# Four causal masks in one block, and another order of the Q, K and V weights, in an attention and expert kernel

**Profile.** How to read it: one execution, slowest core, us unless ns; L and a number is a source line. 1 busy time by engine, 2 the same in 40 slices (tenths; PEclk the granted TensorE clock), 3 DMA queues, 4 the chain that set the end, 5 groups by cost and what they waited for, 6 DMA issues and landing times.

```text
span 2386.5 us, 32861 instructions; the slowest of 8 cores (2369.5 to 2386.5 us)
## 1 busy us (share of the span) xinstructions
PE 1918.9 (80%) x12448; PEld 1136.7 (48%) x12448; DVE 634.6 (27%) x1606; ACT 495.9 (21%) x1140; POOL 165.0 (7%) x193
## 2 busy tenths in 40 slices
PE   3999998446657486785955388999999999999998
PEld 2677775212223232332422264555555666666663
DVE  2322330544332323313133121222222222222220
ACT  1333333101102020110200131222222222222220
POOL 1111110110100000000000100000000000000000
PEclk9999999668788787887987688999999999999999
DMA  8222121321221212102011992111101111111110
GB/s 158 65 81 80 55 81 54 93 84 48 81 62 45 62 44 62 45 23 62 23 45 27 180 166 57 45 45 45 30 29 40 45 45 45 45 37 45 45 36 36
DMA packets 41163, 142.80 MB, mean 60 GB/s; under 512 B 4114, under 2 KB 4114, under 8 KB 37938
## 3 DMA queue, kind: packets, MB, share of 16 engines
q0 software_dynamic: 25552, 73.42, 13.3%
q1 hardware_dynamic: 15458, 67.28, 9.3%
HBM read 113.44 MB, written 50.33 MB: 69 GB/s over the span
## 4 chain that ended last, share of the span: by engine, by line
PE 75%; DVE 11%; issue 5%; DMA 4%; ACT 2%; another core or an unknown queue 1%; DVEq 1%; POOL 0%; ACTq 0%; SPq 0%; POOLq 0%
PE ph L949 20%; PE psc L588 10%; PE pout L858 9%; PE pout L860 9%; PE pqk L394 8%; PE pctx L639 6%; PE pctx L641 6%; PE pv L355 5%; DMA wqkv<-wvT 2%; DMA arena<-w1s 2%; DVE x2b L662 2%; DVE stt L665 2%; DVE maskg L543 2%; DVE xr L666 2%
## 5 line engine op out<-in xcount | busy, mean ns | idle before, releaser
L949 PE MATMUL ph<-ln2Tg,arena 128*128 128x256 bf16 x4096 | 490.5, 285 | 41.6 <-DMA arena<-w1s 38.4
L949 PEld LDWEIGHTS ph<-ln2Tg,arena 128*128 128x128 bf16 x4096 | 387.8, 102 | 146.2 <-issue 48.3
L639 PE MATMUL pctx<-arena,probsT 128*128 128x512 bf16 x528 | 223.8, 424 | 282.0 <-DVE probsT L609 282.0
L969 ACT ACTIVATE hT<-ph,b_s 128x256 bf16<-128x256 f32 x512 | 242.4, 473 | 761.1 <-PE ph L949 761.0
L858 PE MATMUL pout<-arena,hT 128*128 128x512 bf16 x1024 | 389.5, 380 | 8.3 <-DMA b_s<-b 8.3
L860 PE MATMUL pout<-arena,hT 128*128 128x512 bf16 x1024 | 389.3, 380 | 0.0
L588 PE MATMUL psc<-qbuf,arena 128*128 128x512 bf16 x1152 | 266.2, 395 | 33.7 <-ACT probsT L601 26.5
L978 DVE TENSOR_TENSOR hT<-hT,gbc 128x256 bf16<-128x256 bf16 x512 | 149.7, 292 | 379.5 <-ACT hT L969 379.5
L394 PE MATMUL pqk<-xlnT,wqkv 128*128 128x256 bf16 x2048 | 232.0, 275 | 16.5 <-ACT qstage L412 12.0
L639 PEld LDWEIGHTS pctx<-arena,probsT 128*128 128x128 bf16 x528 | 56.6, 107 | 360.8 <-issue 313.5
L641 PE MATMUL pctx<-arena,probsT 128*128 128x512 bf16 x528 | 227.6, 431 | 0.0
(11 more groups left out here) (95 smaller groups left out, 1063.5 us busy)
## 6 DMA issues: line engine op xcount, KB each, us to landing
xbuf<-x SPq DMA_DIRECT2D x32, 512.0 KB, 4.9
xr<-x SPq DMA_DIRECT2D x32, 512.0 KB, 4.2
x_scr<-x2b POOLq DMA_DIRECT2D x32, 512.0 KB, 4.9
x2g<-x_scr SPq DMA_DIRECT2D x16, 1024.0 KB, 8.0
out<-outsb POOLq DMA_DIRECT2D x32, 512.0 KB, 2.9
qt_scr<-qstage POOLq DMA_DIRECT2D x16, 512.0 KB, 3.8
qbuf<-qt_scr SPq DMA_DIRECT2D x8, 1024.0 KB, 7.8
ln2t_scr<-ln2Ts POOLq DMA_DIRECT2D x32, 256.0 KB, 3.5
```

Source lines behind the costliest of these rows:

```text
L639: pe.matmul(pctx[:, 0:512], lhs, arena[:, base:base + 512], start=st, stop=sp)
L949: mm = pe.matmul(ph[hc % 2][:, 0:256], arena[:, kd * 4096 + hc * 128: kd * 4096 + hc * 128 + 128], ln2Tg[:, gc % 2, kd, :], start=(kd == 0 ...
L969: s.activation(hT[:, gc % 2, hc, :], ph[hc % 2][:, 0:256], AF.Gelu, bias=b1s[:, hc:hc + 1]))
```

**Starting point.**

| | before |
|---|---|
| measured times | 2378.66 and 2448.63 us (median 2413.64) |
| profiled execution, its own time | 2388.01 us |
| its span | 2386.5 us |
| TensorE busy | 1918.9 us, 80% |
| VectorE busy | 634.6 us, 27% |
| A2, stretch 412 to 700 us: TensorE busy, granted clock | 154.3 us, 0.74 |
| A2, stretch 700 to 1309 us: TensorE busy, granted clock | 423.9 us, 0.84 |
| stretch 1400 to 2386 us (experts): TensorE busy, granted clock | 937.0 us, 0.96 |
| first Q burst, wait for the Q weights | 4.5 us |
| first V burst, wait for the V weights, until 62.1 us | 3.3 us |

**Computes.**

```python
x = x + attn(layernorm(x), Wq, Wk, Wv)      # causal, one head, dk = 1024, N = 4096
x = x + ffn(layernorm(x), ...)              # 8 experts of 512, top-2 gates, gelu
# attn: scores = q @ k.T / 32; mask above the diagonal; softmax; @ v
# ffn:  gates = softmax of the two largest of (cosine score + route score)
#       out = sum over e of gates[e] * (gelu(x @ w1[e] + b1[e]) @ w2[e] + b2[e])
```

**Patch.** Three things are changed. The Q, K and V weight loads are issued in the order K, V, Q; the K and V loads and the first loads of x no longer wait for the setup's last result `cw`. In each group of A1 the K units run before the Q units, and the waits on `qstage` and its spill are moved accordingly. In A2 the four mask multiplies of a group are emitted together, ahead of its first PV tile, instead of one ahead of each tile.

```diff
             def a1_gpsimd(g):
-                g.wait_ge(sVe.h, V["cw"])
-                for i, wh in enumerate([wqT_h, wkT_h, wvT_h]):
+                for i, wh in [(1, wkT_h), (2, wvT_h)]:
                     V["wqkv%d" % i] = sWt[i].inc(g.dma_start(
                         out=wqkv[:, i, :, :],
                         in_=wh.rearrange("(kd p) m -> p kd m", p=128)), 16)
+                g.wait_ge(sVe.h, V["cw"])
+                V["wqkv0"] = sWt[0].inc(g.dma_start(
+                    out=wqkv[:, 0, :, :],
+                    in_=wqT_h.rearrange("(kd p) m -> p kd m", p=128)), 16)
...
                 def a1_sync_t(sync, t=t):
-                    if t == 0:
-                        sync.wait_ge(sVe.h, V["cw"])
...
                 def a1_gp_g(gp, g=g):
-                    gp.wait_ge(sAc.h, qk_ev[(g, 7)])
+                    gp.wait_ge(sAc.h, qk_ev[(g, 15)])
...
                 for u in range(16):
-                    proj, m = u // 8, u % 8
+                    proj, m = 1 - u // 8, u % 8
...
-                        if u == 0 and g >= 1:
+                        if u == 8 and g >= 1:
                             s.wait_ge(sSp.h, qspill[g - 1])
...
-                def emit_a2_mask(j, g2=g2):
-                    def a2_ve_mask(v, j=j, g2=g2):
+                def a2_ve_mask(v, g2=g2):
+                    for j in range(4 * g2, 4 * g2 + 4):
                         off = (j - 4 * g2) * 128
                         v.wait_ge(sAc.h, V["exp_%d_%d" % (g2, j)])
                         mask_done[j] = sVe.inc(v.tensor_tensor(
                             probsT[:, j, off:off + 128],
                             probsT[:, j, off:off + 128],
                             cmask[:], ALU.mult))
-                    blk.vector(a2_ve_mask)
+                blk.vector(a2_ve_mask)
 
                 for tl in range(4):
                     t = 4 * g2 + tl
-                    emit_a2_mask(t)
```

**Predicted.** The prediction took TensorE in the attention stage to be bound by waits for masks behind VectorE's chain; 158 us for the masks plus 5 us for the start, 163 us off 2388, gave 2225 us, between 2185 and 2262.

**After the run.** The kernel now needs 8.8% less time.

The changed kernel is faster: the ratio of its time to that of the kernel before is 0.9117, with a 95% interval of 0.9059 to 0.9174. Its profiled execution took 2178.10 us, against 2388.01 us. Both kernels also have executions in which the cores of one die are granted a lower clock and the time is longer; these stay out of the ratio, but they lift the plain medians (2187.35 us of 11 executions, and 2437.26 us of 10 before).

The account below looks back on a forecast made before the run.

Parts of the forecast that it names:

- the start: Start of the kernel: K and V weights issued about 10 us earlier, Q last; counted as 5 us saved.
- the main cause: Attention stage: PV waits 12.0 us per tile for a mask behind VectorE's chain; masks ahead leave 1.6 us, saving 158 us.
- The floor: Attention tiles: VectorE's chain and the wait for an x2 store let no cycle take less than 15.75 us.
- The other side of the sum: Attention tiles: a cycle of n steps takes 14.4 + 0.47n us before, against the larger of 15.75 and 1.6 + 0.47n after.
- The low clock after a wait: PV tiles: n steps take about 0.47n + 2.4 us, the 2.4 being the low clock after each gap.
- The way to a slower kernel: Stretch from 700 to 1309 us: clock granted 0.55 instead of 0.84 adds 224 us, about 2449 us; slower 0.01.

**Why the time fell by 210 us and not by 163.**

The forecast was 2225 us, between 2185 and 2262 us: 158 us off for the masks and 5 us for the start. The profiled 2178.10 us lies 7 us below that range; the plain median of 2187.35 us lies just inside it, which is luck, since the ratio of 0.9117 on the profiled 2388.01 us gives 2177 us. The direction and the main cause were right; the gain forecast was too small.

PV below is the product of probabilities and V, done in tiles of 128 queries; a tile with n steps has n times three matmuls. A cycle runs from VectorE's first operation on one finished tile to that on the next. Four tiles make a group, so there are 24 cycles inside the groups.

**The main cause was right.** VectorE works off its list in order, and the mask that a PV tile needs stood behind the whole chain of the tile before. The prediction said that TensorE would then wait 1.6 us instead of 12.0 us. Behind a long tile it does, and a tile of 30 steps has a cycle of 15.93 us instead of 28.55. The waits for masks (282.0 us in 24 waits) are gone; what came in their place, for the context eviction, is 2.3 us on average, since VectorE is late in the short tiles. With the masks moved and nothing else, the kernel took 2177.3 us, against 2178.1 us with the whole change and 2388.0 us before. The 24 cycles inside the groups fell from 536.8 to 329.6 us, by 207.2 of the 209.9 us between the spans.

**The floor was too high; this is the term of the sum that was mis-sized.** The prediction let no tile cycle in less than 15.75 us, because a short tile in the old trace took that long and ended in a wait for the store of `x2`, and so it forecast 158 us for the masks. In the changed kernel the 18 cycles of groups 0 to 5 measure 12.64 to 12.78 us in seven cases, 13.1 to 15.2 us in ten, and 6.64 us in the first. A cycle that ends in the store is the 8.7 us until the store is issued plus the store itself. The store that was read had been issued at 439.11 us and released VectorE at 446.23, 7.1 us, 3 us after a load of 1024 KB of q had been issued; in a short tile of the changed kernel it lands in 3.8 us. The page before gave 4.9 us as the median of 32 such stores, and with it the floor would have been 13.6 us by the same working (an estimate); the cycles of groups 1 to 6 measured 13.7 us on average. One instance, and a crowded one, was taken for the rule. The other side of the sum held: 14.4 + 0.47n over the 24 old cycles gives 537 us, and they measured 536.8, although the first of group 0 took 9.7 us and not 15.3. The 49 us missed lie in the groups 0 to 6, where the floor acts (0 to 34 us forecast for each, 8.5 to 37.1 saved); in group 7, where it hardly does, 38.4 us were forecast and 37.9 came.

**That there is a floor was right.** With the mask half way down the chain, 5.6 us after the tile, the tile of 6 steps kept its 12.75 us, while that of 30 steps took 21.9 instead of 15.9 us. With the store of `x2` issued ahead of the other store on GpSimd's list, the short tiles fell to 11.35 us and the profiled time from 2178.1 to 2138.9 us. So in the changed kernel the floor is VectorE's chain of 11.35 us plus the wait for that store, and the wait cost about 39 us, 35.5 of them in the cycles. TensorE shows the floor as waits at two places, the context eviction (53.9 us) and the transposes (about 39 us); the prediction named only the first.

**The low clock after a wait was right.** PV had been taken as 0.47 us a step plus 2.4 us for each gap. With 50 useless matmuls in each wait, and the masks left behind the chain, the kernel took 2343.4 us against 2380.3, and the cycles 494.8 us against 536.8. So the low clock cost the old cycles 42 us. The change itself got back less of it: its PV matmuls are busy 25.6 us less than before (268.5 against 294.1 us, and 247.3 us with the waits filled), and most of the rest of its 207 us is waiting that went: the waits for masks, evictions and transposes sum to 93 us instead of 282. In the long tiles the gap of about 1.6 us left the clock at 1.00. In the short ones TensorE still stands idle and the clock still falls (0.73 in the cycle of 15.02 us, with TensorE busy for 5.6 us of it), but there VectorE and the store set the cycle. The Trainium skill (TensorE: Matmul & The Clock Gate, Loop structure matters more than you think) says that a copy out of PSUM between dense groups of matmuls doesn't break the clock while a long wait ahead of each matmul does; this trace agrees, with 1.00 after 1.6 us and 0.50 after 12 us.

**The start was not worth 5 us.** With the early loads and the K-before-Q order alone the kernel took 2380.9 us against 2381.3, ratio 0.9994 (0.9982 to 1.0005). The weights arrive earlier, but the small setup loads and the first x tiles share the DMA engines with them: VectorE's first instruction moved from 6.27 to 12.35 us, the statistics of the second pair of x tiles from 36.99 to 39.84 us, and ScalarE's evictions, which stand behind those, let the first long burst go at 46.9 instead of 44.0 us. Here the prediction took earlier weights for an earlier start, without asking what else the first burst waits for. The Trainium skill (DMA: Bandwidth & Descriptors, Issuing engines are not separate DMA queues) says that DMAs of different issuing engines interleave on the same 16 engines; the trace agrees, as the setup and x loads are SyncE's and the weights GpSimd's.

**The way to a slower kernel did not come.** The prediction feared a granted clock of 0.55 in the denser attention stage, which would have made the time 2449 us. From 700 us to the end of its attention stage the changed kernel shows 0.97, where the kernel before had 0.84.

**What to carry to other kernels.**

Look at what stands ahead of a small operation in its engine's list, not at how long it takes: a mask of 0.22 us cost 207 us in 24 tiles by its place. When a wait goes, the next limit is the larger of the engine's own chain and the transfer that its buffers wait for; take that transfer's length from the median of its kind, not from one instance, and look whether it can be issued earlier. And price a gap on TensorE with the matmuls behind it, which run at half clock if the gap is long.

**What the runs showed of the hardware that I had not expected.**

- A gap of 3.3 us on TensorE cost nearly as much clock as one of 12 us. After both the clock stood at 0.50 for 3.4 to 4.2 us of PV (16.1 us for the tile of 30 steps with the short gap, 16.6 us with the long one, 14.5 us with a gap of 1.2 us). Filling most of each wait with matmuls gained the kernel 10 us at most; filling nearly all of it gained 37 us.
- The same store of 512 KB landed 3.8 us or 6.05 us after its issue. The long ones fall in the third tile of the groups (cycles of 13.4 to 15.6 us there), where the 1024 KB load of q has been issued about 3 us before (493.66 and 496.99 us in one tile). That this load is what delays them was not tested.
